# Decoder layer on one core: spectra turned, channel sums moved to ScalarE and VectorE, the tail of the cross-attention reordered

## Chip, cores and metric

One core of one Trainium2 chip runs the whole layer in one program. The metric is the device time of that core in microseconds (us); the median over several runs is given, and one execution is also recorded by the hardware profiler. The engines are named PE (TensorE), DVE (VectorE), ACT (ScalarE), POOL (GpSimd) and SP (SyncE, which here only issues DMAs).

## What is computed

A decoder layer with a norm behind each of three sublayers, for x of (B=4, T=512, C=128):

```
x = layernorm(x + causal_attention(x))               # 8 query heads of 16, one key and one value head
x = layernorm(x + autocorrelation(x, context))       # context of 77 rows, padded to 512
x = layernorm(x + quantised_gated_ffn(x))            # 4-bit weights, 16-bit activations, inner size 384

def autocorrelation(x, context):
    q, k, v = x @ Wq + bq, context @ Wk + bk, context @ Wv + bv      # k and v padded with zero rows
    qf, kf = rfft(q over time), rfft(k over time)
    corr = irfft(qf.real * kf.real - 1j * qf.imag * kf.imag)
    weights, delay = top_k(mean of corr over channels, 12)
    rolled = [v rolled by d for d in delay]
    return sum(softmax(weights) * rolled) @ Wo + bo
```

The layer norms divide by the standard deviation and have no weights. The quantised part needs the largest absolute value over the whole tensor before it can round, so each such scale is a point that all batches have to reach.

## The kernel before, in words

**The loop.** The causal attention runs as 96 units (4 batches of 24; three units make one group of heads over a set of key tiles). Batch b's 24 slots are called block b. PE computes scores (L1242, L1245) three units ahead, ACT takes exponentials (L592), POOL cuts the diagonal tiles with `select` (L536) every fourth unit, and PE multiplies with the values two units behind (`value_step`, L1264). Ahead of them PE and DVE find the row maxima of a coming half block: PE's products (L1286) are reduced by DVE's custom instruction (L832), the parts combined (L843), turned on PE, copied by ACT to `mrow` (L628) and put by SP into the rows of the stacked queries (`max_rows`, L416). The queries are stacked in three parts of reduced precision: ACT and DVE make the first two, POOL the third (`q_third`, L491), and SP sends each part out and back (L390, L400, `bounce`). All side work hangs in tables by slot: `PE_SLOTS`, `ACT_SLOTS`, `DVE_SLOTS`, `POOL_SLOTS` and the ONCE tables name which job is issued before which unit. An engine takes its instructions in that order, and SP's queue is one written list as well.

**Side jobs of a block.** The previous batch's heads are turned (`heads_out`, `attn_turn`, L1343, L1348) and projected (`attn_proj`), DVE takes the statistics, POOL makes 1/sqrt (`inv_std`, L497 to L509: add epsilon, power, and two steps for a shift), ACT normalises (L671), POOL folds the time axis into an even and an odd half (`fold_halves`) and adds the output bias to the residual (`add_bo`). Then PE takes the spectrum (`freq`, L1299): channels on the output's partitions, 512 frequencies along the columns, in 8 instructions of 256. DVE multiplies it with the context's spectrum `zT` (L908) and PE sums over channels by a product with a column of ones (`freq_sum`, L1357), which ACT copies to `spec`. `weights` (L981) are seven DVE steps that quantise the FFN's weights.

**The tail.** After the loop the last batch goes the same way, and the delays are found in two groups, batches 0 to 2 and batch 3: PE's inverse (L1389, odd and even part in two halves of one bank), DVE's sum and difference (`inverse_sums`, L989), the twelve largest (`largest_delays`, `delay_weights`), ACT's exponential, DVE's sum, its reciprocal (L1048) and three scaled writes of a wrapped row (to L1057), SP's store and a strided load back (`shift`, 80 rows, each one later by a step). PE multiplies these with the context's values `vo` (`delayed`, L1451), onto the residual. The second norms follow: DVE's statistics, POOL's chain (L497, L502, L509), ACT's normalisation (L743, DVE for the last batch), DVE's largest value (L1069). Warm-up matmuls on constants (L1221) stand between PE's steps.

**The end.** After the last of the FFN's scales, ACT rounds (L804) in pieces, DVE applies signs (L1190), POOL scales the down projection's weights `wT` (L569), PE multiplies (L1530), and the third norms go through DVE's statistics (L849), POOL (L497 to L509, the last batch in halves, L577), ACT or DVE (L1210), and out.

## Time and profile before

| what | value |
|---|---|
| median of 3 runs | 242.17 us (240.88 to 243.04) |
| profiled execution: time, its span | 241.56 us, 239.8 us |
| PE busy | 194.9 us (81% of the span) |
| DVE busy | 180.3 us (75%) |
| ACT busy | 150.2 us (63%) |
| POOL busy | 80.5 us (34%) |

The span runs from the first to the last recorded instruction; 1.76 us of the execution lie around it. A timeline's times count from the span's start. A row gives the start, the duration, the engine, the line of the kernel and the operation with its output and inputs; names such as `early_p` are buffers that several tiles share in turn. "x8" means that eight instructions of one kind stand in the row, and the bracket at the end says how long the engine idled before it and which instruction released it.

### The profile page before, as it was taken

To read this page: it belongs to the slowest core of one execution; us is meant where nothing else is said; L and a number is where in the kernel's file an instruction comes from. 1 tells how busy PE (TensorE), PEld (TensorE's weight loads), DVE (VectorE), ACT (ScalarE), POOL (GpSimd) and SP (SyncE) were. 2 spreads that over 40 slices of the span, in tenths; PEclk is the share of its full clock that TensorE was granted. 3 is DMA by queue.
4 is the path that set the end of the run, shared out by engine and by line. 5 is a ranking of instruction groups with operands and counts; after the bars stand their busy time and mean duration, and the time that the engine had idled before them with its cause. 6 is when DMAs were issued, how large, how long until landed. Compare 5 with 4: busy or idle time off the path is not lost.

```text
span 239.8 us, 3677 instructions
## 1 busy us (share of the span) xinstructions
PE 194.9 (81%) x1126; PEld 102.9 (43%) x1126; DVE 180.3 (75%) x587; ACT 150.2 (63%) x260; POOL 80.5 (34%) x119
## 2 busy tenths in 40 slices
PE   7788699889997999799959998787899452594970
PEld 2343133435553556355525644553344211242960
DVE  6597995798589676968441288976778999798972
ACT  2642744768668656857874210155998999999643
POOL 5002111214245711572187040083001599102184
PEclk9997957999999999999998999999999896569998
DMA  3906411830055100000000000210000000000015
GB/s 82 290 29 143 117 50 53 167 128 0 2 113 114 64 5 0 5 4 2 3 0 0 0 0 4 82 27 5 0 0 0 0 0 0 0 0 0 3 35 141
DMA packets 7380, 10.01 MB, mean 42 GB/s; under 512 B 1033, under 2 KB 5213, under 8 KB 7073
## 3 DMA queue, kind: packets, MB, share of 16 engines
q1 hardware_dynamic: 7105, 9.70, 15.6%
q8 instruction: 9, 0.15, 0.3%
q10 hardware_dynamic: 256, 0.08, 0.2%
q14 instruction: 10, 0.08, 0.1%
HBM read 7.45 MB, written 2.24 MB: 40 GB/s over the span
## 4 chain that ended last, share of the span: by engine, by line
PE 45%; DVE 32%; issue 11%; POOL 8%; ACT 3%; POOLq 0%; DVEq 0%
PE ps L1264 8%; PE ps L1286 6%; DVE masked L832 6%; PE ps L1508 5%; POOL rstd L502 4%; PE ps L1242 3%; DVE early_q L1131 3%; PE ps L1299 3%; DVE amax L1126 3%; DVE stats L849 2%; ACT early_x L804 2%; PE ps L1310 2%; PE ps L1245 2%; POOL veps L497 2%; PE ps L1353 2%
## 5 line engine op out<-in xcount | busy, mean ns | idle before, releaser
L832 DVE CUSTOM_DVE_ANT_0 masked<-ps,maskf 128x128 bf16<-128x128 f32 (+3 forms) x128 | 57.1, 487 | 17.0 <-PE ps L1286 16.5
L592 ACT ACTIVATE early_p<-ps 128x384 f32<-128x384 f32 (+1 forms) x96 | 47.7, 524 | 22.2 <-PE ps L1242 13.1
L1286 PE MATMUL ps<-kstack,early_q 96*128 96x128 bf16 (+3 forms) x128 | 34.2, 325 | 7.8 <-DVE mpos L832 6.8
L536 POOL TENSOR_SCALAR_AFFINE_SELECT early_p<-early_p 128x512 f32<-128x512 f32 (+1 forms) x24 | 19.0, 794 | 56.2 <-ACT early_p L592 56.2
L1508 PE MATMUL ps<-early_z,wT 128*128 128x512 f32 x48 | 23.0, 636 | 4.0 <-ACT early_p L758 3.1
L1264 PE MATMUL ps<-early_p,vaug 128*32 128x512 f32 (+3 forms) x256 | 23.2, 458 | 2.0 <-POOL early_p L536 2.0
L1242 PE MATMUL ps<-early_q,kstack 99*128 99x512 bf16 (+1 forms) x64 | 22.3, 364 | 0.7 <-ACT early_q L692 0.4
L1286 PEld LDWEIGHTS ps<-kstack,early_q 96*128 96x128 bf16 x128 | 11.4, 105 | 24.6 <-DVE mpos L832 17.8
L1221 PE MATMUL ps<-warm 128*128 128x512 bf16 x69 | 18.9, 407 | 1.5 <-DVE warm L918 1.5
L497 POOL TENSOR_SCALAR veps<-mv 128x4 f32<-128x4 f32 x11 | 4.3, 395 | 36.2 <-DVE mv L852 35.8
L1508 PEld LDWEIGHTS ps<-early_z,wT 128*128 128x128 f32 x48 | 9.2, 199 | 16.8 <-issue 8.4
L567 POOL TENSOR_TENSOR early_p<-early_p,x1b 128x512 f32<-128x512 f32 x6 | 8.3, 1396 | 23.5 <-DVE amax L1126 23.5
L1489 PE MATMUL ps<-ident,amax 128*128 128x128 f32 x10 | 2.9, 385 | 11.9 <-DVE amax L1091 11.9
L1530 PE MATMUL ps<-wT,early_p 128*128 128x128 f32 x96 | 11.0, 276 | 1.3 <-POOL wT L569 1.3
L502 POOL TENSOR_TENSOR rstd<-veps,half 128x4 f32<-128x4 f32 x10 | 11.5, 1146 | 0.8
L1530 PEld LDWEIGHTS ps<-wT,early_p 128*128 128x128 f32 x96 | 10.8, 192 | 1.8 <-POOL wT L569 1.8
L1242 PEld LDWEIGHTS ps<-early_q,kstack 99*128 99x128 bf16 x64 | 6.4, 100 | 11.1 <-ACT early_p L592 5.7
L1221 PEld LDWEIGHTS ps<-warm 128*128 128x128 bf16 x69 | 7.1, 105 | 9.0 <-issue 2.7
L832 DVE DVE_READ_ACCUMULATOR2_ANT mpos<- 128x1 f32 x128 | 10.6, 83 | 0.0
L849 DVE BATCH_NORM_STATS2 stats<-ps 128x6 f32<-128x128 f32 x36 | 7.9, 280 | 2.9 <-PE ps L1353 2.7
L1245 PE MATMUL ps<-early_q,kstack 99*128 99x256 bf16 x32 | 9.7, 306 | 0.5 <-ACT early_p L592 0.5
L743 ACT ACTIVATE early_xT<-ps,shiftn,rstd 128x128 f32<-128x128 f32 x13 | 5.0, 457 | 8.2 <-POOL shiftn L509 8.2
(195 smaller groups left out, 420.9 us busy)
## 6 DMA issues: line engine op xcount, KB each, us to landing
early_q<-q_parts SPq DMA_DIRECT2D x18, 128.0 KB, 4.0
q_parts<-q SPq DMA_DIRECT2D x9, 128.0 KB, 1.7
early_xT<-in_xT_dram SPq DMA_DIRECT2D x4, 256.0 KB, 3.5
out_dram<-early_z SPq DMA_DIRECT2D x3, 256.0 KB, 2.3
wraw<-in_ffn_dram SPq DMA_DIRECT2D x1, 576.0 KB, 4.1
...
```

What stands on the lines that cost most here:

```text
L502: ins = g.tensor_tensor(rstd[:, n], veps[:, :], half[:, :], ALU.pow)
L536: g.affine_select(out=v, in_=v, compare_op=ALU.is_ge, fill=0.0, base=0, pattern=pattern, channel_multiplier=-1).then_inc(probs_ready, 1)
L592: s.activation(probs[:, n % RING, 0:w], ps[:, n % AHEAD, 0:w], ACT.Exp, scale=SCALE).then_inc(exp_done, 1)
L832: ins = v.tensor_tensor_reduce(masked[m % 2][:, j * w:(j + 1) * w], ps[:, 3 + m % 2, j * w:(j + 1) * w], maskf[:, T - w:T], 1.0, LOWEST, A ...
L849: ins = v.bn_stats(stats[:, n % 2, t, :], z[t])
L1221: mm(ps[:, bank, :], warm[:, 0:P], warm[:, :], start=True, stop=True)
L1242: last = mm(sc[:, 0:T - P * kind], k[0:NM, P * kind:P * (kind + 1)], q[0:NM, h, P * kind:T], start=True, stop=True)
L1245: mm(sc[:, 0:2 * P], k[0:NM, 2 * P:3 * P], q[0:NM, h, 2 * P:T], start=True, stop=True)
L1264: last = mm(heads[32 * hh:32 * hh + 32, P * j:T], va[:, j, :], pt, start=(j == 0), stop=(j == 3))
L1286: last = mm(o, qstack[b % 3][0:NS, h0 + h, P * t:P * (t + 1)], kstack[b % 3][0:NS, 0:w], start=True, stop=True)
L1508: mm(ps[:, k % HRING, :], wT[:, k // (B * NI), kk % NI, :], xq[:, kk // NI, :], start=True, stop=True)\
L1530: last = mm(down(b, t, t + 1), up[:, b, i * T + P * t:i * T + P * (t + 1)], wT[:, 2, i, :], start=False, stop=(i == NI - 1 and (t == NT - ...
```

## The change

It does the following.

- **Warm-ups in slots 0 to 4:** seven warm-up matmuls of 512 columns, where there were none.
- **Spectra turned.** `freq` now has frequencies on the output's partitions and channels along the columns: 16 instructions of 128 columns (8 f32 matmuls) for 8 of 256. `ctx_z` is turned likewise (4 matmuls of 128 for one of 512) and `zT` becomes `zf`.
- **Channel sums.** `freq_sum` leaves PE. For batches 0 and 1 ACT sums the four pieces of the product with an accumulated output, in slots 1, 2, 4 and 5 of two blocks later; for batches 2 and 3 DVE's product becomes four `tensor_tensor_reduce` with the sum accumulated into `spec`. A new job `ctx_dc` (slot 35) makes the constant term of frequency 0 for all batches at once.
- **Slots.** DVE's `weights` steps stand at 73, 74, 75, 76, 78, 79, 81 instead of 74 to 88; POOL's `q_third` goes from before `inv_std` in slot 11 to slot 12, `add_bo` from 19 to 20, `add_bp` from 20 to 8.
- **Tail order.** PE puts x into the projection's bank first, and the first inverse goes around the last projection. Each inverse is split: the odd half goes into its own bank with its own signal, the even half follows. DVE's `largest_delays` of group 0 stand between the last first-norm statistics and its normalisation, its `delay_weights` before the last spectrum's product.
- **Undivided weights.** The row of exponentials of the chosen delays is written reversed straight to `wrap` (SP stores it twice), and goes out undivided. DVE's reciprocal goes through a diagonal, PE's product with ones (`weight_sum`) and ACT's copy to a column, by which ACT scales `vo` of each batch; `delayed` waits for that.
- **Norms.** For the second and third norms POOL only makes `rstd`; DVE makes the shift in one instruction (`shift_of`), and its statistics, shifts and maxima are interleaved. The last third norm goes through POOL in one piece.
- **wT** is scaled by ACT, ahead of the rounded pieces, instead of POOL.

```diff
@@ tables
 PE_SLOTS = {
-    2: [("freq_sum", -2)],
-PE_ONCE = {... 30: [("ctx_z", 0)], 54: ...
+PE_ONCE = {... 30: [("ctx_z", 0)], 35: [("ctx_dc",)], 54: ...
 ACT_SLOTS = {
-    3: [("freq_sum", -2)],
+    1: [("freq_sum", -2, 0)],
+    2: [("freq_sum", -2, 1)],
+    4: [("freq_sum", -2, 2)],
+    5: [("freq_sum", -2, 3)],
-DVE_ONCE = ... {n: [("weights", i)] for i, n in enumerate((74, 76, 78, 80, 82, 86, 88))}
+DVE_ONCE = ... {n: [("weights", i)] for i, n in enumerate((73, 74, 75, 76, 78, 79, 81))}
 POOL_SLOTS = {
-    11: [("q_third", 2), ("inv_std", -1)],
+    8: [("add_bp", 0)],
+    11: [("inv_std", -1)],
+    12: [("q_third", 2)],
     18: [("fold", -1)],
-    19: [("add_bo", -1)],
-    20: [("add_bp", 0)],
+    20: [("add_bo", -1)],
-TAIL_JOBS = [("freq_sum", B - 2), ("heads_out", B - 1, 1), ("attn_turn", B - 1), ("attn_proj", B - 1), ("inverse", 0), ("freq", B - 1),
-             ("freq_sum", B - 1), ("inverse", 1)]
+TAIL_JOBS = [("heads_out", B - 1, 1), ("attn_turn", B - 1), ("inverse", 0), ("attn_proj", B - 1), ("freq", B - 1), ("inverse", 1),
+             ("weight_sum", 0), ("weight_sum", 1)]
@@ POOL, inv_std
                 ins = g.tensor_tensor(rstd[:, n], veps[:, :], half[:, :], ALU.pow)
-                if n == 2 * B - 1:
+                if n >= B:
                     ins.then_inc(rstd_last, 1)
-                    pool.wait_ge(rstd_last, 1)
-                else:
-                    link(ins)
+                    return
+                link(ins)
@@ ACT
+            def channel_sum(b, f):
...
+                c = slice(P * f, P * (f + 1))
+                if f == 0:
+                    ins = s.activation(summed[:, c], prod[:, c], ACT.Identity, bias=dcq[:, b:b + 1], accum_out=spec[:, f, b:b + 1])
+                else:
+                    ins = s.activation(summed[:, c], prod[:, c], ACT.Copy, accum_out=spec[:, f, b:b + 1])
+                ins.then_inc(spec_made, 1)
...
+                elif kind == "weight_sum":
...
+                    s.activation(wcol[:, bs[0]:bs[-1] + 1], src[:, 0:len(bs)], ACT.Copy).then_inc(wcol_made, 1)
+                    act.wait_ge(wcol_made, job[1] + 1)
+                    for b in bs:
+                        s.activation(vo[:, b], vo[:, b], ACT.Copy, scale=wcol[0:SHIFT_ROWS, b:b + 1]).then_inc(vo_scaled, 1)
...
             act.wait_ge(scales_o, 1)
+            s.activation(wT[:, 2], wT[:, 2], ACT.Copy, scale=col(SO)).then_inc(wd_made, 1)
@@ DVE
+            def shift_of(n):
+
+                dve.wait_ge(rstd_last, n - B + 1)
+                v.scalar_tensor_tensor(shiftn[:, n], mv[:, n, :, 0], -1.0, rstd[:, n], ALU.mult, ALU.mult).then_inc(rstd_made, 1)
...
-                    v.tensor_tensor(prod[:, :], src, zT[:, b, :], ALU.mult).then_inc(freed(job), 1)
+                    if b < B - 2:
+                        v.tensor_tensor(prod[:, :], src, zf[:, b].rearrange("p f c -> p (f c)"), ALU.mult).then_inc(freed(job), 1)
+                    else:
+                        for f in range(NT):
+                            ins = v.tensor_tensor_reduce(prod[:, P * f:P * (f + 1)], src[:, P * f:P * (f + 1)], zf[:, b, f, :], 1.0,
+                                                         dc[:, b:b + 1] if f == 0 else 0.0, ALU.mult, ALU.add,
+                                                         accum_out=spec[:, f, b:b + 1])
...
+            def finish_weights(g):
...
+                back = bass.AP(tensor=a.tensor, offset=a.offset + T - 1, ap=[a.ap[0], [-1, T]])
+                v.scalar_tensor_tensor(back, corr3[0:n, :], LOWEST, ecorr[0:n, :], ALU.is_equal, ALU.mult,
+                                       accum_out=wsum[0:n, :]).then_inc(wrap_made, 1)
+                dve.wait_ge(wrap_made, g + 1)
+                link(v.reciprocal(wrec[0:n, :], wsum[0:n, :]))
+                v.tensor_scalar(wdiag[0:n, 0:n], ident[0:n, 0:n], wrec[0:n, 0:1], None, ALU.mult).then_inc(wdiag_made, 1)
...
+            second_stats(0)
+            second_stats(1)
+            shift_of(B)
+            second_stats(2)
+            shift_of(B + 1)
+            largest_x2(0)
+            shift_of(B + 2)
+            second_stats(B - 1)
             largest_x2(1)
-            largest_x2(2)
             n = 2 * B - 1
+            shift_of(n)
...
             signed(len(SIGN_PIECES) - 1)
+            shift_of(2 * B)
             third_norm(1)
             third_norm(2)
+            shift_of(2 * B + 1)
             third_norm(B - 1, range(NHALF))
+            shift_of(2 * B + 2)
             third_norm(B - 1, range(NHALF, NT))
@@ PE, loop
+                if n < LAG + STEP - 1:
+                    warm_up(5, 2 if n < 2 else 1)
                 if n >= LAG and (n - LAG) % STEP == STEP - 1:
                     value_step((n - LAG) // STEP)
@@ PE, tail
-            side(spectrum_sum)
+            put(bank(projected), x[:, B - 1])
             side(heads_2)
-            put(bank(projected), x[:, B - 1])
+            inverse_odd(first_inverse)
             side(turned)
+            side(first_inverse)
+            side(projected)
             residual(0)
-            side(projected)
-            side(first_inverse)
             residual(1)
             residual(2)
+            done(pe, first_inverse)
             warm_up(5, 4)
             freq(spectrum, range(NT))
-            warm_up(5, 1)
-            side(last_sum)
+            warm_up(5, 4)
+            inverse_odd(last_inverse)
             side(last_inverse)
+            warm_up(5, 4)
+            done(pe, last_inverse)
             residual(B - 1)
+            side(first_weights)
             warm_up(5, 10)
...
-            warm_up(5, 7)
+            side(last_weights)
+            warm_up(5, 4)
             delayed(B - 1)
```

## Rows read from the trace of the kernel before

**Rows 1.** The page, part 4: the chain of waits, shares by engine

```profile
PE 45%; DVE 32%; issue 11%; POOL 8%; ACT 3%; POOLq 0%; DVEq 0%
```

**Rows 2.** Windows: us; busy us (instructions) per engine; PE's granted clock; DMA share; GB/s

```profile
25.90:29.40 3.50, 1.96 (x7) 0.42 (x6) 3.47 (x13) 2.41 (x5) 0.65 (x1) 0.97 0.43 115
29.40:35.60 6.20, 5.67 (x21) 1.84 (x21) 5.88 (x26) 2.60 (x6) 0.64 (x1) 0.50 0.22 83
35.60:39.50 3.90, 3.90 (x18) 1.70 (x18) 1.97 (x10) 1.19 (x3) 0.00 (x0) 0.51 0.25 70
138.50:142.30 3.80, 3.34 (x12) 1.16 (x10) 3.18 (x10) 0.00 (x0) 1.28 (x2) 1.00 0.00 0
153.83:154.81 0.98, 0.98 (x10) 0.94 (x10) 0.94 (x5) 0.00 (x0) 0.00 (x0) 1.00 0.00 0
```

**Rows 3.** Timeline of block 1: start, us, engine, line, operation, [idle before, releaser]

```profile
67.72 1.16 POOL L491 TENSOR_TENSOR q<-qrest,q 128x512 bf16<-128x512 f32 x1 [1.27 <-ACT q L681]
...
72.97 0.65 POOL L536 TENSOR_SCALAR_AFFINE_SELECT early_p<-early_p 128x512 f32<-128x512 f32 x1
...
75.01 0.74 SPq L416 DMA_DIRECT2D early_q<-mrow  x1
...
78.86 0.38 PE L1242 MATMUL ps<-early_q,kstack 99*128 99x512 bf16 x1
```

**Rows 4.** Timeline, start of block 3

```profile
108.71 0.81 PE L1357 MATMUL ps<-ones,prod 128*128 128x1 f32 x6
...
109.31 0.17 DVE L843 TENSOR_TENSOR mparts<-mrest,mparts 128x16 bf16<-128x16 f32 x1
...
110.12 0.57 ACT L628 ACTIVATE mrow<-ps 12x512 bf16<-12x512 f32 x1
...
113.76 0.39 PE L1348 MATMUL ps<-ident,attn 128*128 128x128 f32 x2
```

**Rows 5.** Timeline, middle of block 3

```profile
120.49 1.36 DVE L981 TENSOR_TENSOR early_w<-early_w,wscl 128x1152 f32<-128x1152 f32 x1
...
120.62 2.13 POOL L502 TENSOR_TENSOR rstd<-veps,half 128x4 f32<-128x4 f32 x1
...
124.02 0.64 PE L1264 MATMUL ps<-early_p,vaug 128*32 128x512 f32 x4 [1.97 <-POOL early_p L536]
```

**Rows 6.** Groups by line and form: xcount, busy us, mean ns, idle

```profile
L832 DVE CUSTOM_DVE_ANT_0 masked<-ps,maskf 128x128 bf16<-128x128 f32 x32 | 7.4, 287 | 0.0
...
L671 ACT ACTIVATE early<-z,shiftn,rstd 128x128 f32<-128x128 f32 x12 | 5.2, 480 | 1.8 <-POOL shiftn L509 1.8
...
L804 ACT ACTIVATE early_x<-early_q,scl 128x384 int16<-128x384 f32 x1 | 0.6, 614 | 0.3 <-DVE scl L1104 0.3
```

**Rows 7.** Timeline of the tail

```profile
144.31 0.69 DVE L908 TENSOR_TENSOR prod<-ps,early_z 128x512 f32<-128x512 f32 x1 [0.44 <-DVE corr L1036]
...
146.71 1.89 PE L1389 MATMUL ps<-early_x,spec 128*1 128x256 f32 x8 [0.31 <-issue]
...
148.63 0.41 DVE L989 COPY codd<-ps 1x256 f32<-1x256 f32 x1 [0.34 <-PE ps L1389]
...
153.34 1.16 PE L1451 MATMUL ps<-vo,shift 80*128 80x128 f32 x8 [1.52 <-DMA shift<-wrapped_weights]
...
158.45 1.04 POOL L502 TENSOR_TENSOR rstd<-veps,half 128x4 f32<-128x4 f32 x1
...
160.48 1.03 POOL L502 TENSOR_TENSOR rstd<-veps,half 128x4 f32<-128x4 f32 x1
...
165.36 0.69 DVE L1069 TENSOR_REDUCE amax<-early_xT 128x1 f32<-128x512 f32 x1
```

**Rows 8.** Timeline of the end

```profile
224.17 1.76 DVE L1190 TENSOR_TENSOR early_p<-early_x,early 128x1536 f32<-128x1536 int16 x1 [0.31 <-ACT early_x L804]
...
227.23 1.64 POOL L497 TENSOR_SCALAR veps<-mv 128x4 f32<-128x4 f32 x1 [6.17 <-DVE mv L852]
...
236.81 0.73 DVE L1210 TENSOR_SCALAR early_z<-ps,mv,rstd 128x128 f32<-128x128 f32 x2 [0.29 <-POOL rstd L577]
```

More of the change, by code:

```diff
@@ L636, in side @@
                     s.activation(attnT[:, :], src, ACT.Copy).then_inc(freed(job), 1)
-                elif kind == "freq_sum":
+                elif kind == "ctx_dc":
                     landed(act, job)
-                    s.activation(spec[:, :, job[1]], src[:, 0:NT], ACT.Copy).then_inc(freed(job), 1)
+                    s.activation(dcq[:, :], src[:, 0:B], ACT.Copy, scale=1.0 / C)
+                    s.activation(dc[:, :], src[:, 0:B], ACT.Copy).then_inc(freed(job), 1)
                 elif kind == "ctx_vT":
@@ L1294, in freq, with inverse_half, inverse_odd @@
                 for t in tiles:
-                    odd, half = divmod(t, NHALF)
-                    if half == 0:
+                    odd = t // NHALF
+                    if t % NHALF == 0:
                         pe.wait_ge(fold_made, 2 * job[1] + odd + 1)
-                    f = slice(odd * TH, (odd + 1) * TH)
-                    last = mm(bank(job)[:, f], fold[:, odd, half, :], dft[:, half, f], start=(half == 0), stop=(half == NHALF - 1))
+                    f = slice(P * t, P * (t + 1))
+                    for half in range(NHALF):
+                        last = mm(bank(job)[:, f], dft[:, half, f], fold[:, odd, half, :], start=(half == 0), stop=(half == NHALF - 1))
                 if t == NT - 1:
                     last.then_inc(misc_filled, 1)
+            def inverse_half(job, odd):
+                bs = DELAY_GROUPS[job[1]]
+                for half in range(NHALF):
+                    f = NHALF * odd + half
+                    out = ps[:, 3, :] if odd else bank(job)
+                    last = mm(out[0:len(bs), odd * TH:(odd + 1) * TH], spec[:, f, bs[0]:bs[-1] + 1], idft[:, f, :],
+                              start=(half == 0), stop=(half == NHALF - 1))
+                return last
+            def inverse_odd(job):
+                if job[1] > 0:
+                    done(pe, ("inverse", job[1] - 1))
+                done(pe, ("freq", DELAY_GROUPS[job[1]][-1]))
+                pe.wait_ge(smax_read, NMAX * HALVES)
+                pe.wait_ge(spec_made, NT * (B - 2))
+                pe.wait_ge(s_idft, 16)
+                inverse_half(job, 1).then_inc(odd_filled, 1)
             def side(job):
@@ L1377, in side @@
                     pe.wait_ge(s_dft0, 16)
-                    last = mm(misc, kq[:, job[1], :], dft[0:S2, 0, :], start=True, stop=True)
+                    for f in range(NT):
+                        last = mm(misc[:, P * f:P * (f + 1)], dft[0:S2, 0, P * f:P * (f + 1)], kq[:, job[1], :], start=True, stop=True)
                 elif kind == "ctx_vo":
@@ L1383, in side @@
                 elif kind == "inverse":
-                    bs = DELAY_GROUPS[job[1]]
-                    done(pe, ("freq_sum", bs[-1]))
-                    pe.wait_ge(s_idft, 16)
-                    for f in range(NT):
-                        odd, half = divmod(f, NHALF)
-                        last = mm(misc[0:len(bs), odd * TH:(odd + 1) * TH], spec[:, f, bs[0]:bs[-1] + 1], idft[:, f, :],
-                                  start=(half == 0), stop=(half == NHALF - 1))
+                    last = inverse_half(job, 0)
                 last.then_inc(misc_filled, 1)
```

162 lines of the change are left out of this document (87 added, 75 removed).

## Prediction, made before the changed kernel was run

> **What bounds the kernel now.** I read the page's chain of waits first: TensorE (PE) and VectorE (DVE) hold 45% and 32% of it, GpSimd (POOL) 8%, ScalarE (ACT) 3% [rows 1]. So no engine bounds alone, and each stage has to be read by itself. Third, the timeline around every moved step, engine by engine: who is early, who is late, and by how much [rows 3 to 5, 7, 8]. Last, the prices by form [rows 6].
>
> **Start (slots 0 to 4).** Seven warm-up matmuls of 512 columns go in, at most 0.38 us each (the score's row of that width [rows 3]). They stand where DVE bounds, so they are costed at nothing; that cover is DVE's 5.88 of 6.2 us, and without it they cost up to 2.7 us. If they hold the clock, the 3.9 us of pure PE work from 35.6 to 39.5 halve; less what DVE then has to do itself, I take **-1.6** (bounds 0 and -1.95).
>
> **Spectra turned.** A spectrum goes from 8 f32 matmul instructions of 256 columns to 16 of 128, the context's from 2 of 512 to 8 of 128. The streamed columns stay the same. Eight of 256 took 1.89 us [rows 7]; eight of 128 took 1.16 [rows 7] and four 0.60 [rows 4], so by 0.14 each sixteen would take 2.28. As the columns are the same I take 0; bounds 0 and +0.4 for the one spectrum on the path. The new job ctx_dc is 8 one-column instructions on PE and two tiny copies on ACT at slot 35; by the six one-column instructions in 0.81 [rows 4] it is 1.0 us. Behind it PE idles for DVE's maxima, so I take **+0.1** (bounds 0 and +1.0).
>
> **q_third, one slot later.** In block 1 it ran on POOL at 67.72 for 1.16 us. Now it stands behind inv_std(0), which waits for DVE's statistics, and behind the next selection, which ended at 73.62 [rows 3]: it ends at 74.8 or later, 5.9 us late. Behind its store SP holds two loads of the second part, the load of the third and then the max rows of the next half (issued at 75.01). The third's load waits for the store to land, so I let the max rows go out at 77.4, 2.4 late, and land near 79.5 (an estimate: 2.1 us later). PE wants them for the score at 78.86 [rows 3] and works without a gap there. **+0.7** (bounds 0 and +2.0). The same move in block 0 hides: those loads are wanted a block later.
>
> **Channel sums on ACT.** Out go, twice, PE's products with the ones column and ACT's copy; in come eight ACT instructions of 128 columns with an accumulated output, which the trace does not show. Nearest: 0.48 us for a 128x128 ACTIVATE with two pointers [rows 6]. Bounds for four: 0.92 (DVE's cut pieces of 128 columns, 32 in 7.4 us, 0.23 apart [rows 6]) and 2.3 (four times the 0.57 of an eviction [rows 4]); I take 1.9, since the first row has engine and size. In block 2 ACT has room, but DVE's maxima bound PE: **-0.1**. In block 3 the removed PE work ends at 109.52, and the next thing on PE is max_rows, which waits for DVE's 109.48 [rows 4]. So the removal frees nothing there. ACT works nearly without a gap; two of its pieces stand ahead of the eviction at 110.12, whose bank the transpose behind it needs: about **+0.4** (bounds -0.1 and +0.8). DVE now has four weight steps, not two, ahead of heads_out (the size of the 1.36 of [rows 5], and a reciprocal): 1.35 us late, done near 113.5, and PE wants it at 113.76 [rows 4]; costed at nothing, with PE 0.4 late as the cover, and without that at most +0.3.
>
> The Trainium skill (VectorE: DVE Perf Modes, "The TRN2 errata — SBUF-src ops pay a fixed extra latency per instruction") speaks against such cutting: each instruction that reads SBUF pays a fixed latency, so many small tiles pay it many times. By its ScalarE line a 128-column piece is about 0.29 us (an estimate), four 1.2, and block 3 would lose about 0.1 instead of 0.4. For DVE the trace hardly bears it out: 0.23 us from piece to piece [rows 6]. For ACT's summing form no run here shows it yet.
>
> **POOL's rstd in block 3.** It took 2.13 us at 120.62 while DVE's last weight step ran from 120.49 for 1.36 [rows 5]; undisturbed it takes 1.04 [rows 7]. PE idled 1.97 us for the selection behind it [rows 5]. The weight steps now end by about 116.4, so pow and the small step before it give back 1.45 us, and PE's clock need not fall after that idling: **-1.6** (bounds -0.5 and -2.5). add_bo goes behind the last selection, add_bp is long done: no more than this.
>
> The Trainium skill (GPSIMD Engine Reference, "1. Specifications") says that GpSimd shares its SBUF interfaces with VectorE and contends with Vector instructions that have two SBUF inputs; the trace agrees (2.13 against 1.04). By that rule the earlier weight steps also slow two selections in block 3, by up to 1.4 us; PE waits for no selection but the one at 124.02, so that is hidden. Had it been false, block 3 would give back nothing, and the sum would be 1.6 higher.
>
> **Tail.** PE takes x in first, then heads_out (0.6 earlier), then half an inverse. The last projection still lands as before, and the first group's maxima fill DVE's wait for POOL; folding and spectrum come as before. The product becomes four pieces, 4 x 0.23 = 0.92 against 0.69 [rows 6, 7]; from 144.31 it ends at 145.2 instead of 145.0. From there, before: sums, copy, whole inverse until 146.71 + 1.89, copy of the odd half until 148.63 + 0.41 = 149.04, then the addition [rows 7]. Now the two halves of the inverse follow the product, 145.2 + 0.1 + 1.89 = 147.2, the copy beside the second: 1.85 earlier. Of what comes behind, the division and three scalings go, DVE's 0.98 from 153.83 to 154.81 [rows 2]: the last weights leave **2.8 us earlier**. But DVE's statistics of the last batch now stand behind shift_of for batch 2, which waits for POOL. Group 0's matmuls, now at 153.34 [rows 7], start 1.7 earlier, not 2.2 as their weights do: vo's scaling on ACT stands behind the second exponential, and ten warm-ups behind that; the scaling of the last vo also holds the first normalise, 0.5. Then POOL runs three times 0.3 + 1.04 = 1.35 (2.03 before, the spacing of [rows 7]): by these steps statistics(3) run 158.95 to 160.2, rstd is there at 161.6, the normalised tile at 162.9, and two maxima of 0.69 end at 164.3 against 165.36 + 0.69 = 166.05. **-1.7** (bounds -1.0 and -2.8).
>
> **End.** ACT takes the scaling of wT, which POOL did, ahead of its six roundings: at the form's 0.6 us [rows 6], overlapped, 0.5. DVE already waited 0.31 for them [rows 8], so its products are 0.5 late. The third norms: POOL's first small step took 1.64 us beside DVE's last product, of the 1.76 of [rows 8], and will again. That was hidden on DVE; now shift_of(8) waits for it on DVE, and behind it statistics 1 and 2, then shift_of(9), half of batch 3, shift_of(10), the other half. Worked through with 1.35 on POOL for each norm, the last rstd ends at 237.15 and y at 238.65, against 236.81 + 0.73 = 237.54: **+1.1** (bounds +0.2, with POOL not held up, and +1.6).
>
> **Sum.** -1.6 + 0.1 + 0.7 - 0.1 + 0.4 - 1.6 - 1.7 + 1.1 = -2.7. The profiled execution took 241.56 (span 239.8 and 1.76 around it): 238.9. The median of the runs is 242.17, 0.6 above it; halfway gives **239.2**.
>
> **Rivals.** (1) The clock falls at the start all the same: two warm-ups stand ahead of the fall, five behind it. No gain, and up to 1.5 lost (five at twice 0.38, less DVE's cover): 240.8 to 242.3. For it: PE still idles for DVE there; against: PE's busy share rises. (2) Slower than before: PE has no work from about 140.5 to 142.1 (residuals and four warm-ups are done, the folding is not), where it now idles 0.5 in 3.8 [rows 2]. Before 142.1 it is then as little busy as it was before the fall at 29.4 (1.96 of 3.5). At half clock the spectrum loses 1.95, the warm-ups that hold up the inverse 0.75, the inverse 1.9: +4.6, 243.8. It decides from 2.9 on, that is when the low clock reaches the inverse's first half. Against it: the clock was full through this whole stretch before. (3) The new waits do not form: rows in time, ACT's pieces cheap, POOL not held up at the end: 239.2 - 0.7 - 0.4 - 0.9 = 237.2. (4) The change only shifts waits: the gain in the tail is taken back by shift_of on DVE in both norms: 240.9.
>
> **How the numbers follow.** Forecast 0.46 (238.2 to 240.2), rival 1 0.18, rival 2 0.12, rival 3 0.16, rival 4 0.08. The range leaves out most of rival 2 and the far end of rival 3: 236.5 to 242.5; the forecast's own is 238.2 to 240.2. This measurement can tell about 1% from no change: faster means below 239.75, slower above 244.6. Faster: four fifths of the forecast, all of rival 3, a little of 4: 0.54. Slower: the far half of rival 2: 0.07. Between them 0.39.
>
> **What would show it.** Right: a full clock from 29 to 40; POOL's rstd in block 3 near 1.05; last weights nearly 3 us earlier but the maxima of x2 less than 2; DVE idle before shift_of in the third norms; the end after the last scales longer by 1. Wrong: a low clock near 142; a score in block 2 with no wait for max rows; ACT pieces far from 0.48; a tail gain of 3 kept whole.

## The result and the profile after

The changed kernel takes 238.43 us (237.91 to 238.98), the kernel before, run beside it, 241.56: a ratio of 0.986 (0.982 to 0.990), 3.1 us less. The profiled execution has a span of 236.5 us against 239.8, and a mean granted clock of 0.933 against 0.924. The busy times of PE (192.6 us), DVE (180.2) and ACT (152.9) moved by less than 3 us, POOL's (74.9) fell by 5.6.

What it is made of is read from marks that both kernels pass: POOL's selection of a group of heads (L536 before, L544 after), the last value step, the last step of the largest value of x2, the last of the FFN's scales, the last tile of y. The timeline of before at these marks (the last tile of y is in [rows 8]):

```profile
65.35 1.10 POOL L536 TENSOR_SCALAR_AFFINE_SELECT early_p<-early_p 128x1024 f32<-128x1024 f32 x1 [4.71 <-ACT early_p L592]
...
83.49 0.64 POOL L536 TENSOR_SCALAR_AFFINE_SELECT early_p<-early_p 128x512 f32<-128x512 f32 x1 [1.57 <-ACT early_p L592]
...
100.56 0.64 POOL L536 TENSOR_SCALAR_AFFINE_SELECT early_p<-early_p 128x512 f32<-128x512 f32 x1 [1.19 <-ACT early_p L592]
...
115.71 1.10 POOL L536 TENSOR_SCALAR_AFFINE_SELECT early_p<-early_p 128x1024 f32<-128x1024 f32 x1 [3.33 <-ACT early_p L592]
...
124.71 0.64 POOL L536 TENSOR_SCALAR_AFFINE_SELECT early_p<-early_p 128x512 f32<-128x512 f32 x1 [0.75 <-ACT early_p L592]
...
131.14 0.86 PE L1264 MATMUL ps<-early_p,vaug 128*32 128x256 f32 x16
...
166.09 0.16 DVE L1091 TENSOR_REDUCE amax<-amax 128x1 f32<-128x4 f32 x1
...
219.38 0.16 DVE L1104 TENSOR_TENSOR scl<-scl 128x1 f32<-128x1 f32 x1
```

The same marks in the timeline of after:

```profile
63.33 1.10 POOL L544 TENSOR_SCALAR_AFFINE_SELECT early_p<-early_p 128x1024 f32<-128x1024 f32 x1 [4.74 <-ACT early_p L592]
...
83.29 0.64 POOL L544 TENSOR_SCALAR_AFFINE_SELECT early_p<-early_p 128x512 f32<-128x512 f32 x1 [3.46 <-ACT early_p L592]
...
100.31 0.64 POOL L544 TENSOR_SCALAR_AFFINE_SELECT early_p<-early_p 128x512 f32<-128x512 f32 x1 [1.19 <-ACT early_p L592]
...
115.70 1.30 POOL L544 TENSOR_SCALAR_AFFINE_SELECT early_p<-early_p 128x1024 f32<-128x1024 f32 x1 [2.65 <-ACT early_p L592]
...
123.21 0.64 POOL L544 TENSOR_SCALAR_AFFINE_SELECT early_p<-early_p 128x512 f32<-128x512 f32 x1 [0.75 <-ACT early_p L592]
...
129.03 0.86 PE L1316 MATMUL ps<-early_p,vaug 128*32 128x256 f32 x16
...
161.78 0.16 DVE L1140 TENSOR_REDUCE amax<-amax 128x1 f32<-128x4 f32 x1
...
215.07 0.16 DVE L1153 TENSOR_TENSOR scl<-scl 128x1 f32<-128x1 f32 x1
...
232.87 1.37 DVE L1262 TENSOR_SCALAR early_z<-ps,mv,rstd 128x128 f32<-128x128 f32 x4 [1.47 <-POOL rstd L511]
```

Each stage is the time from one mark to the next; the last column is the forecast's sum over that stage.

| stage | what lies in it | before | after | change | forecast |
|---|---|---|---|---|---|
| 1, to the selection at 65.35 | start, warm-ups | 65.35 | 63.33 | -2.02 | -1.6 |
| 2, to 83.49 | ctx_dc, q_third | 18.14 | 19.96 | +1.82 | +0.8 |
| 3, to 100.56 | sums of block 2 | 17.07 | 17.02 | -0.05 | -0.1 |
| 4, to 115.71 | sums of block 3 | 15.15 | 15.39 | +0.24 | +0.4 |
| 5 and 6, to 132.00 | POOL's power, clock | 16.29 | 14.19 | -2.10 | -1.6 |
| 7, to 166.09 | tail | 34.09 | 31.89 | -2.20 | -1.7 |
| 8, to 219.38 | FFN, not changed | 53.29 | 53.29 | 0 | 0 |
| 9, to the last y | the end | 18.16 | 19.17 | +1.01 | +1.1 |
| sum | | 237.54 | 234.24 | -3.30 | -2.7 |

**Stage 1.** The windows of after, in the columns of [rows 2]: the clock still falls, but it is up again from 31 on, where before it was down until 39.5.

```profile
27.60:31.00 3.40, 3.39 (x10) 1.41 (x11) 2.87 (x9) 0.49 (x1) 0.65 (x1) 0.52 0.83 222
31.00:34.00 3.00, 2.49 (x17) 1.14 (x15) 2.52 (x10) 1.38 (x3) 0.00 (x0) 1.00 0.02 7
34.00:39.50 5.50, 5.02 (x38) 1.87 (x35) 4.42 (x24) 3.48 (x8) 2.08 (x3) 1.00 0.16 50
```

**Stage 2.** The timeline of after, beside [rows 3]: ctx_dc holds PE from 67.66 (after 0.38 of waiting for its bank); q_third stands at 71.59 instead of 67.72; the max rows go out at 74.84, though ACT had them 1.24 earlier (its eviction, at 73.03 for 0.57); and PE's score waits 1.11 for them. In between, at 72.49, PE waits 0.31 for DVE's maxima.

```profile
67.66 1.05 PE L1431 MATMUL ps<-bqT,kf 128*128 128x1 f32 x8 [0.38 <-DVE z L927]
...
71.59 1.16 POOL L498 TENSOR_TENSOR q<-qrest,q 128x512 bf16<-128x512 f32 x1
...
72.49 0.39 PE L1338 MATMUL ps<-kstack,early_q 96*128 96x256 bf16 x2 [0.31 <-DVE mpos L855]
...
74.84 0.74 SPq L421 DMA_DIRECT2D early_q<-mrow  x1
...
78.62 0.38 PE L1294 MATMUL ps<-early_q,kstack 99*128 99x512 bf16 x1 [1.11 <-DMA early_q<-mrow]
```

In before the same product waited longer for the maxima:

```profile
74.01 0.39 PE L1286 MATMUL ps<-kstack,early_q 96*128 96x256 bf16 x2 [1.05 <-DVE mpos L832]
```

**Stages 4 and 5.** In the timeline of after, beside [rows 4, 5], ACT's pieces stand between its exponentials, one 0.29 us ahead of the next instruction, and the eviction of the max rows comes as late as before (110.08, in a loop that was 0.25 ahead). POOL's power takes 1.05 instead of 2.13, and PE waits 0.44 for the selection behind it instead of 1.97.

```profile
109.05 0.31 ACT L685 ACTIVATE summed<-prod 128x128 f32<-128x128 f32 x1
109.25 0.20 ACT L685 ACTIVATION_READ_ACCUMULATOR summed<-prod 128x1 f32 x1
109.34 0.87 ACT L592 ACTIVATE early_p<-ps 128x384 f32<-128x384 f32 x2
110.08 0.57 ACT L628 ACTIVATE mrow<-ps 12x512 bf16<-12x512 f32 x1
...
120.20 1.05 POOL L511 TENSOR_TENSOR rstd<-veps,half 128x4 f32<-128x4 f32 x1
...
122.51 1.07 PE L1316 MATMUL ps<-early_p,vaug 128*32 128x512 f32 x8 [0.44 <-POOL early_p L544]
```

**Stages 7 and 9.** The timeline of the tail and of the end of after, beside [rows 7, 8]: group 0's matmuls at 149.62, the last weights out at 149.68, the last batch's statistics at 156.67 behind three shifts; at the end, DVE stops 1.23 us for its first shift.

```profile
149.00 0.68 DVE L1080 SCALAR_TENSOR_TENSOR wrap<-corr,ecorr 1x512 f32<-1x512 f32 x1
...
149.62 1.16 PE L1530 MATMUL ps<-vo,shift 80*128 80x128 f32 x8
...
156.67 0.88 DVE L872 BATCH_NORM_STATS2 stats<-ps 128x6 f32<-128x128 f32 x4
...
160.48 1.27 DVE L1111 TENSOR_REDUCE amax<-early_xT 128x1 f32<-128x512 f32 x2
...
215.26 0.61 ACT L831 ACTIVATE wT<-wT,scl 128x384 f32<-128x384 f32 x1 [0.25 <-DVE scl L1153]
...
220.36 1.76 DVE L1239 TENSOR_TENSOR early_p<-early_x,early 128x1536 f32<-128x1536 int16 x1 [0.42 <-ACT early_x L826]
...
223.42 1.64 POOL L506 TENSOR_SCALAR veps<-mv 128x4 f32<-128x4 f32 x1 [22.94 <-DVE mv L875]
...
226.20 0.16 DVE L881 SCALAR_TENSOR_TENSOR shiftn<-mv,rstd 128x4 f32<-128x4 f32 x1 [1.23 <-POOL rstd L511]
```

### The profile page after: what moved, and what is told of

It is laid out like the page before. It is cut to its first block, busy times and chain, and to the rows that moved or that the text cites. A ratio compares the mean times of both kernels' runs of the same rounds, so it can differ in the third digit from the quotient of the medians.

```text
span 236.5 us, 3800 instructions
## 1 busy us (share of the span) xinstructions
PE 192.6 (81%) x1165; PEld 106.2 (45%) x1165; DVE 180.2 (76%) x602; ACT 152.9 (65%) x281; POOL 74.9 (32%) x102
## 4 chain that ended last, share of the span: by engine, by line
PE 38%; DVE 33%; issue 10%; POOL 7%; DMA 5%; ACT 4%; POOLq 0%; DVEq 0%; SPq 0%; ACTq 0%
PE ps L1316 6%; DVE masked L855 6%; PE ps L1593 6%; PE ps L1338 5%; POOL rstd L511 4%; DVE early_q L1180 3%; DVE stats L872 3%; PE ps L1352 3%; DVE amax L1175 3%; PE ps L1294 3%; PE ps L1383 2%; ACT early_x L826 2%; PE ps L1273 2%; POOL veps L506 2%; PE ps L1426 2%
## 5 line engine op out<-in xcount | busy, mean ns | idle before, releaser
L544 POOL TENSOR_SCALAR_AFFINE_SELECT early_p<-early_p 128x512 f32<-128x512 f32 (+1 forms) x24 | 19.9, 829 | 58.3 <-ACT early_p L592 58.3
L1338 PE MATMUL ps<-kstack,early_q 96*128 96x128 bf16 (+3 forms) x128 | 31.8, 306 | 7.8 <-DVE mpos L855 7.0
L1273 PE MATMUL ps<-warm 128*128 128x512 bf16 x80 | 23.1, 413 | 1.5 <-DVE warm L956 1.5
L1316 PE MATMUL ps<-early_p,vaug 128*32 128x512 f32 (+3 forms) x256 | 22.2, 442 | 0.4 <-POOL early_p L544 0.4
L1615 PE MATMUL ps<-wT,early_p 128*128 128x128 f32 x96 | 13.6, 314 | 0.8 <-DVE early_p L1239 0.8
L1615 PEld LDWEIGHTS ps<-wT,early_p 128*128 128x128 f32 x96 | 13.4, 230 | 1.5 <-ACT wT L831 1.5
L1273 PEld LDWEIGHTS ps<-warm 128*128 128x128 bf16 x80 | 7.9, 103 | 9.4 <-issue 2.7
L1352 PE MATMUL ps<-fold,early_x 128*128 128x128 f32 x64 | 9.1, 279 | 1.4 <-DVE fold L1097 1.4
L1175 DVE TENSOR_REDUCE amax<-early_q 128x1 f32<-128x512 f32 x12 | 7.4, 678 | 3.4 <-ACT early_q L780 3.4
L753 ACT ACTIVATE ecorr<-corr,ntop 3x512 f32<-3x512 f32 (+1 forms) x2 | 1.4, 720 | 13.2 <-DVE ntop L1062 13.2
```

The lines of the kernel that those rows point to most:

```text
L544: g.affine_select(out=v, in_=v, compare_op=ALU.is_ge, fill=0.0, base=0, pattern=pattern, channel_multiplier=-1).then_inc(probs_ready, 1)
L1175: return v.tensor_reduce(amax[:, row, kk:kk + 1], hid[:, kk // NI, (kk % NI) * T:(kk % NI + 1) * T], AX.X, ALU.max, apply_absolute_value=True)
L1273: mm(ps[:, bank, :], warm[:, 0:P], warm[:, :], start=True, stop=True)
L1316: last = mm(heads[32 * hh:32 * hh + 32, P * j:T], va[:, j, :], pt, start=(j == 0), stop=(j == 3))
L1338: last = mm(o, qstack[b % 3][0:NS, h0 + h, P * t:P * (t + 1)], kstack[b % 3][0:NS, 0:w], start=True, stop=True)
L1352: last = mm(bank(job)[:, f], dft[:, half, f], fold[:, odd, half, :], start=(half == 0), stop=(half == NHALF - 1))
```

## The experiments

Each is the changed kernel with the edit shown (one starts from the kernel before). Times carry a scatter of about half a per cent from one execution to the next, so most verdicts rest on the stages of the profile, read at the marks above; stage 5 here ends at 124.71, stage 6 at 132.00.

| run | median us | ratio to before (95%) | 1 | 2 | 3 | 4 | 5 | 6 | 7 | 8 | 9 |
|---|---|---|---|---|---|---|---|---|---|---|---|
| before | 240.99 to 242.33 | 1 | 65.35 | 18.14 | 17.07 | 15.15 | 9.00 | 7.29 | 34.09 | 53.29 | 18.16 |
| after | 238.43 | 0.986 (0.982 to 0.990) | 63.33 | 19.96 | 17.02 | 15.39 | 7.51 | 6.68 | 31.89 | 53.29 | 19.17 |
| e1 | 240.28 | 0.993 (0.990 to 0.997) | 65.83 | 20.21 | 17.01 | 15.39 | 7.51 | 6.68 | 31.86 | 53.29 | 19.17 |
| e2 | 238.42 | 0.985 (0.981 to 0.990) | 63.43 | 20.21 | 17.02 | 15.39 | 7.51 | 6.68 | 31.98 | 53.30 | 19.18 |
| e3 | 238.32 | 0.987 (0.982 to 0.991) | 64.05 | 19.67 | 17.02 | 15.39 | 7.51 | 6.68 | 31.99 | 54.11 | 19.19 |
| e4 | 237.74 | 0.985 (0.979 to 0.991) | 62.88 | 19.90 | 17.02 | 15.40 | 7.50 | 6.69 | 32.31 | 53.30 | 18.68 |
| e5 | 239.38 | 0.986 (0.977 to 0.995) | 64.03 | 19.06 | 17.02 | 15.39 | 7.50 | 6.68 | 31.83 | 54.29 | 19.18 |
| e6 | 241.77 | 0.998 (0.995 to 1.001) | 63.93 | 19.87 | 17.01 | 15.39 | 8.99 | 7.60 | 31.88 | 54.37 | 19.17 |
| e7 | 238.44 | 0.982 (0.976 to 0.988) | 63.62 | 19.06 | 17.02 | 16.96 | 7.50 | 6.68 | 31.88 | 53.31 | 18.60 |
| e8 | 238.48 | 0.982 (0.976 to 0.988) | 63.54 | 18.15 | 17.08 | 15.14 | 7.50 | 6.64 | 34.54 | 53.29 | 18.72 |
| e9 | 236.17 | 0.977 (0.970 to 0.984) | 64.43 | 18.20 | 17.02 | 15.17 | 7.50 | 6.68 | 31.91 | 53.31 | 18.80 |
| e10 | 239.19 | 0.988 (0.984 to 0.993) | 63.88 | 20.05 | 17.01 | 15.39 | 7.51 | 6.68 | 32.38 | 53.28 | 19.18 |
| e11 | 238.64 | 0.988 (0.981 to 0.995) | 63.00 | 19.76 | 17.02 | 15.39 | 7.51 | 6.68 | 31.96 | 53.61 | 19.18 |

**e1, without the warm-ups in slots 0 to 4.**

```diff
-                if n < LAG + STEP - 1:
-                    warm_up(5, 2 if n < 2 else 1)
```

> The changed kernel without its seven warm-up matmuls in slots 0 to 4. Theory: they hold PE's clock at its upper level from 30 on, and the 2.05 us by which the loop then runs earlier (the selection at 39.85 of before, 38.06 of after; the next ones 2.05 apart) are theirs. Then the low clock is back from about 29 to 39, every step behind it is 2.0 us later, and the time is 238.4 + 2.0 = 240.4. Rival: the earlier add_bp and the other slots of POOL and ACT made the start faster and the clock followed: no difference, 238.4, with a full clock from 30 on.

240.28 us; stage 1 took 65.83. A window of its profile shows why, PE at its lower level in all of it:

```profile
34.00:39.50 5.50, 5.29 (x26) 2.10 (x25) 3.54 (x21) 2.36 (x6) 0.64 (x1) 0.50 0.16 50
```

So the start's gain is the warm-ups', by the clock. Over the eleven profiles that have them (after, e2 to e11) stage 1 took 62.88 to 64.43, 63.65 on average, and 65.35 and 65.83 in the two without: 1.9 us. The spread comes from where the clock falls first. In before, e1, e3, e5, e6, e9 and e10 it fell once already between 19 and 23, in the others not. The window from 19 to 23 of before, of e3 and of after:

```profile
19.00:23.00 4.00, 4.00 (x12) 1.75 (x13) 2.37 (x9) 0.68 (x2) 1.38 (x2) 0.58 0.69 143
```

```profile
19.00:23.00 4.00, 3.80 (x11) 1.72 (x12) 2.45 (x10) 0.91 (x3) 1.38 (x2) 0.57 0.71 146
```

```profile
19.00:23.00 4.00, 3.16 (x30) 1.42 (x31) 3.52 (x17) 1.15 (x3) 1.38 (x2) 1.00 0.64 133
```

The first of the seven warm-ups starts at 27.90 in after, too late to bear on that fall. Of the profiles with the early fall, the five with warm-ups took 64.06 on average and the two without 65.59. Like for like the warm-ups are worth 1.5 us; the rest of the 2.02 is that after's profile happened to have no early fall and before's had one.

**e2, q_third ahead of inv_std again; e3, ctx_dc in slot 43; e5, both.**

```diff
 POOL_SLOTS = {                                   # e2, e5
-    11: [("inv_std", -1)],
-    12: [("q_third", 2)],
+    11: [("q_third", 2), ("inv_std", -1)],
-PE_ONCE = {... 35: [("ctx_dc",)], ...            # e3, e5
+PE_ONCE = {... 43: [("ctx_dc",)], ...
```

> The changed kernel with q_third back in slot 11, ahead of inv_std. Theory: q_third's place holds SP's queue (the max rows of block 2 go out 1.24 us after ACT made them) and with it PE's score at 78.62, which waited 1.27 us longer than its order asks for. PE's wait for those max rows (1.11) goes away and the time is 238.4 - 1.25 = 237.15. Rival: the 1.9 us lost in that stretch are ctx_dc's, which stops PE 0.88 us at 67.3 for its bank, and DVE's maxima behind it: then the time stays at 238.4 and PE waits as long for DVE instead.

> The changed kernel with ctx_dc in slot 43 instead of 35, on a bank that has long been read. Theory: alone it changes nothing that can be measured (238.4, within 0.2), because the max rows of block 2 still come from SP at the same time and PE waits 0.55 us longer for them (1.65 instead of 1.11). Rival: ctx_dc's stop of PE was on the path of its own, and the time falls by 0.55 to 1.4, to 237.0 to 237.9.

> Both edits of the two runs before in one: q_third back ahead of inv_std in slot 11, ctx_dc in slot 43. Theory: the two losses cover each other in block 2 (with ctx_dc in slot 35 PE stops 1.3 us near 68 and its clock fell there in three of the four profiles that have it so; with q_third late PE waits for max rows), so that each alone gives nothing (238.42 and 238.32) and both together give back all of the 1.85 us that the changed kernel lost between 64 and 83: 238.4 - 1.85 = 236.55, with no fall of the clock near 70 and no wait for max rows. Rival: something else holds block 2, and the time stays within 0.5 of 238.4.

e2 gave nothing (238.42), as its rival had it, but not for the rival's reason. PE's wait for the max rows is gone from e2's list of waits; instead the clock fell behind ctx_dc's stop. The window from 68.8 to 72.0 of e2, and then of after:

```profile
68.80:72.00 3.20, 3.20 (x10) 1.30 (x10) 1.63 (x10) 1.25 (x4) 2.34 (x5) 0.50 0.71 123
```

```profile
68.80:72.00 3.20, 3.20 (x33) 1.65 (x31) 2.69 (x14) 2.48 (x7) 2.74 (x6) 1.00 0.01 0
```

The clock also fell there in e1, e4, e6, e10 and e11, all with ctx_dc in slot 35, and in none of e3, e5, e7, e8 and e9, which have it elsewhere or not at all. Where q_third is late the fall costs nothing that shows (19.76 to 20.21, 19.96 on average, against 19.96 without it), since PE waits for the max rows anyway. e3 took 19.67, so ctx_dc's place alone is worth little, as expected, but not as the theory had it: PE's wait for the max rows did not grow to 1.65, it shrank to 0.47, because ctx_dc's work (76.52 to 77.52 in e3) now lies ahead of it:

```profile
79.05 0.38 PE L1294 MATMUL ps<-early_q,kstack 99*128 99x512 bf16 x1 [0.47 <-DMA early_q<-mrow]
```

That score starts 15.00 behind the stage's first mark in e3, 15.29 in after and 13.51 in before. The late max rows thus hold PE by 1.5 to 1.8 wherever ctx_dc stands. With both edits, e5 took 19.06: 0.90 of the 1.82 came back, not all, and the expectation of 1.85 was wrong. What was left over is in e5's timeline: ctx_dc itself, in a stretch where PE has no gap.

```profile
76.50 1.00 PE L1430 MATMUL ps<-bqT,kf 128*128 128x1 f32 x8
```

e5's time shows none of its 0.9: at the start of the FFN (window 162.0 to 165.5) its clock was 0.56, where after had 1.00, and stage 8 took 54.29 instead of 53.29.

**e4, the third norms as before; e7, this with e5's two edits and wT scaled by POOL.**

```diff
 # POOL makes the shift for norms 8 to 10, the last norm in two halves; on DVE:
-            shift_of(2 * B)
             third_norm(1)
             third_norm(2)
-            shift_of(2 * B + 1)
             third_norm(B - 1, range(NHALF))
-            shift_of(2 * B + 2)
 # e7 too: on ACT
-            s.activation(wT[:, 2], wT[:, 2], ACT.Copy, scale=col(SO)).then_inc(wd_made, 1)
```

> The changed kernel with the third norms as before: POOL makes the shifts, the last norm goes through POOL in halves, DVE doesn't stop for a shift. wT stays with ACT. Theory: from the last scales to the end the changed kernel takes 1.02 us longer (18.98 against 17.96), 0.5 of it ACT's scaling and 0.5 to 0.6 DVE's waits for POOL before its shifts; without these waits the time is 238.4 - 0.55 = 237.85. Rival 1: the whole 1.0 is the third norms' (237.4). Rival 2: it is all ACT's scaling ahead of the rounded pieces, and nothing changes (238.4).

> The changed kernel with four parts taken back or moved: q_third ahead of inv_std, ctx_dc in slot 43, the third norms as before with their shifts on POOL, wT scaled by POOL. Theory: -1.85 in block 2, -0.5 by the third norms (as the run with these alone showed in its profile: 18.68 us from the last scales to the end, 19.17 with the change), -0.5 by wT, which comes to all of the 1.0 that the end lost: 238.4 - 2.85 = 235.55, and 18.2 us from the last scales to the end. Rival: wT on ACT is not what costs the other 0.5, or its gain on PE (which starts 0.3 earlier) is lost again: 236.1.

e4's stage 9 took 18.68 and after's 19.17: 0.49 is the shifts', as expected. The clock does not explain it: with the shifts on DVE the stage takes 19.17 to 19.19 in every profile, at the lower level (after) and at the full clock (e10, 19.18). The other 0.5 is wT's scaling: before, which has e4's third norms and wT on POOL, took 18.16, and both ran the first 6 us at the full clock (0.52). And in e7 the third of DVE's long products starts as early as before, 4.78 us behind the last step of the scales (220.81 - 216.03; before 224.17 - 219.38 = 4.79; after 220.36 - 215.07 = 5.29).

```profile
220.81 1.76 DVE L1245 TENSOR_TENSOR early_p<-early_x,early 128x1536 f32<-128x1536 int16 x1 [0.30 <-ACT early_x L833]
```

e7's stage 9 took 18.60 all the same, since PE ran the first 6 us of it at the lower level and DVE waited 0.37, 1.20 and 0.56 for its products. So did e8, whose end is before's, with 18.72. The first 6 us of stage 9 in before, e4, after and e8:

```profile
219.38:225.38 6.00, 4.69 (x40) 4.27 (x39) 5.62 (x8) 5.80 (x6) 1.41 (x1) 1.00 0.01 3
```

```profile
215.00:221.00 6.00, 4.80 (x39) 4.22 (x38) 5.16 (x8) 5.80 (x7) 0.00 (x0) 1.00 0.02 4
```

```profile
215.07:221.07 6.00, 5.19 (x23) 4.61 (x22) 5.17 (x8) 5.81 (x7) 0.00 (x0) 0.51 0.01 1
```

```profile
215.88:221.88 6.00, 5.13 (x22) 4.28 (x21) 5.62 (x8) 5.81 (x6) 1.40 (x1) 0.50 0.01 3
```

So the end's 1.01 holds against a before at the full clock; with the clock at its lower level in both (after against e8) the change loses 0.45 there. e7's clock fell once more, in stage 4 (0.57 from 99 to 103), 1.57 us. So the time was 238.44 where 235.55 was expected.

**e6, the weights' steps in their slots of before.**

```diff
-{n: [("weights", i)] for i, n in enumerate((73, 74, 75, 76, 78, 79, 81))}
+{n: [("weights", i)] for i, n in enumerate((74, 76, 78, 80, 82, 86, 88))}
```

> The changed kernel with the weights' steps in their slots of before (74, 76, 78, 80, 82, 86, 88). Theory: POOL's power in block 3 runs again beside DVE's last step and takes 2.13 instead of 1.05 us, PE waits near 2 us for the selection behind it, its clock falls for some 3 us, and the loop ends 1.5 + 0.6 later: 238.4 + 2.1 = 240.5. Rival 1: the step beside it doesn't slow POOL (power 1.05 in both), the gain in block 3 has to do with the sums taken off PE, and the time stays at 238.4. Rival 2: POOL is held up, but PE's clock stays up: 238.4 + 1.5 = 239.9.

241.77 us, a ratio of 0.998: the gain is gone. Stages 5 and 6 took 2.40 longer than in after (2.1 expected), and the timeline shows the theory's chain; the clock was 0.53 from 124.6 to 128.2. The rest of what e6's profile lost has to do with the clock elsewhere: 0.60 in stage 1, by the early fall, and 1.08 in stage 8 (0.61 from 165.0 to 168.5).

```profile
120.97 1.36 DVE L1019 TENSOR_TENSOR early_w<-early_w,wscl 128x1152 f32<-128x1152 f32 x1
121.11 2.13 POOL L511 TENSOR_TENSOR rstd<-veps,half 128x4 f32<-128x4 f32 x1
...
124.50 1.71 PE L1316 MATMUL ps<-early_p,vaug 128*32 128x512 f32 x8 [1.93 <-POOL early_p L544]
```

**e8, the kernel before with the warm-ups of slots 0 to 4 and the early weights' steps alone.**

```diff
+                if n < LAG + STEP - 1:
+                    warm_up(5, 2 if n < 2 else 1)
-enumerate((74, 76, 78, 80, 82, 86, 88))
+enumerate((73, 74, 75, 76, 78, 79, 81))
```

> The kernel before with only two parts of the change: the seven warm-up matmuls in slots 0 to 4 and the weights' steps at 73 to 81. Theory: these two are worth 2.05 and 2.1 us, and nothing of block 2's loss comes with them, so that they alone give 241.8 - 4.1 = 237.7 (about 0.983 of before), as much as the whole change. Rival: they work only with the turned spectra and the sums off PE (more room on PE in each block): then at most one of them shows, and the time is 239.7 to 241.8.

238.48 us, ratio 0.982: two edits of a line or two do as much as the whole change. Its loop ends at 128.05, 3.95 earlier than before. In its tail, which is before's, the clock fell (0.51 from 144 to 147); stage 7 took 34.54. Some 0.8 of the 3.95 is that e8's profile has no early fall (stage 1 takes 63.30 on average in the profiles with warm-ups and without that fall, 64.06 with it).

**e9, as e7, with ctx_dc in slot 49 and ACT's sums in slots 4 to 7.**

```diff
-PE_ONCE = {... 43: [("ctx_dc",)], ...
+PE_ONCE = {... 49: [("ctx_dc",)], ...
-    1: [("freq_sum", -2, 0)],
-    2: [("freq_sum", -2, 1)],
-    4: [("freq_sum", -2, 2)],
-    5: [("freq_sum", -2, 3)],
+    4: [("freq_sum", -2, 0)],
+    5: [("freq_sum", -2, 1)],
+    6: [("freq_sum", -2, 2)],
+    7: [("freq_sum", -2, 3)],
```

> As the run with four parts back, and ctx_dc in slot 49, where PE waits for DVE's maxima, with ACT's sums in slots 4 to 7. Theory: ctx_dc costs its 0.9 us of PE wherever PE has no gap; from the selection of slot 64.0 to that of 83.1 that run took 19.06 us, the kernel before 18.14, and this one takes 18.15 too. The loop then ends at 128.1 in a profile without a fall of the clock in it (129.9 with the change), and with 31.9, 53.3 and 18.2 for tail, middle and end its time is 235.6; with one fall of PE's clock on the way (they cost 1.0 to 1.5 in the runs so far) 237. Rival: PE isn't the bound there, ctx_dc costs nothing and the 0.9 us come from elsewhere: 19.06 again, and 238.4.

236.17 us, ratio 0.977 (0.970 to 0.984), the best of all. Stage 2 took 18.20 (expected 18.15), so ctx_dc did cost 0.86 of PE in e5 and e7. In slot 49, where PE waits for DVE's maxima, it costs nothing (stages 2 and 3 as in before), though it takes as long:

```profile
81.87 0.95 PE L1435 MATMUL ps<-bqT,kf 128*128 128x1 f32 x8
```

Stage 4 took 15.17: behind the max rows' eviction instead of ahead of it, ACT's sums are free. That two things moved at once from e7 to e9 doesn't blur this: ctx_dc (81.87) lies in stage 2, which ends at 82.63, and ACT's sums start behind it, at 85.74. 235.6 was expected without a fall of the clock and 237 with one; e9's profile has the early fall (stage 1, 64.43) and the lower level at the start of stage 9 (18.80).

**e10, the second norms as before.**

```diff
-            shift_of(B)             # and of B + 1, B + 2; POOL makes the shifts
```

> The changed kernel with the second norms as before: POOL makes the shifts (2.03 us per norm), DVE's statistics don't wait for them. Theory 1 (the prediction's): the shorter chain on POOL, 1.5 instead of 2.03 per norm, gives back what the shifts on DVE cost and a little: POOL's chain would start at 152.2 as now and run 8.05 us, and the largest of x2 would be ready at 162.1, 0.4 later than now; 238.8. Rival: the norms' part is worth most of the 2.2 us that the tail gained, and the time is 239.5 to 240.4.

Stage 7 took 32.38 against 31.89: the norms' part of the tail is worth 0.49 (0.4 expected). Seven other profiles with after's tail took 31.83 to 31.99; in e4 (32.31) group 0's shifted rows landed 0.4 later. The weights and the inverse get the rest by difference, 34.09 - 32.38 = 1.71; no run takes them back by themselves. The time, 239.19, doesn't tell it from the scatter.

**e11, without the four warm-ups ahead of the last spectrum.**

```diff
             done(pe, first_inverse)
-            warm_up(5, 4)
             freq(spectrum, range(NT))
```

> The changed kernel without the four warm-up matmuls that stand between the residuals and the last spectrum. PE then has nothing to do from 136.3 to 139.8 instead of 1.4 us of it. Theory (the prediction's second rival): its clock falls and the spectrum, the inverse and the warm-ups between them run at half clock: up to 4.6 us, 240 to 243. Rival: the clock stays up, and the time is 238.4; or the fall comes and goes before the inverse, and costs 1.0 to 2.0.

Nothing happened: 238.64 us, stage 7 31.96, and the clock stayed up though PE was busy for 0.71 of 3.0 us:

```profile
136.30:139.30 3.00, 0.71 (x2) 0.03 (x1) 2.90 (x10) 0.72 (x1) 1.00 (x1) 1.00 0.00 0
```

## Why the prediction was right, step by step

The forecast was 239.2 with a range of 236.5 to 242.5, and 238.43 was measured. The terms came out with the right sign, all of them. The sum was 0.6 short: three gains (start, power, tail) were sized 1.4 too small together and one loss (stage 2) 1.0 too small. That these nearly cancel is luck, and so is part of the start's gain. (One row of [rows 4], at 113.76, shows two of the four instructions whose 0.60 us the text names, and that of [rows 5] at 124.02 four of eight; no term hangs on this.)

- **Start, -1.6.** Right, and shown by e1. 1.9 on average and 2.02 in the profile look like the bound of 1.95 reached; like for like it was 1.5, and the rest is the early fall, from 19 to 23, which the prediction did not look at.
- **Spectra turned, 0.** Right: stage 4 has a whole spectrum in it, and with ACT's sums out of the way (e9) it took 15.17 against 15.15.
- **ctx_dc, +0.1.** A step that failed. PE's wait for DVE's maxima behind it did hide a part, as was told: it shrank from 1.05 to 0.31. But ctx_dc first stopped for a bank that DVE still had to read (0.38), and the product behind that wait came 0.50 later than in before, counted from the stage's first mark (9.16 against 8.66). In slot 43, with no gap behind it, ctx_dc costs 0.86 (e7 against e9). And its stop in slot 35 was followed by a fall of the clock in six of the seven profiles that have it there; with that fall it holds stage 2 at 20.21 by itself (e2), past the upper bound of 1.0 that was worked out.
- **q_third, +0.7.** The mechanism is shown as told, through POOL, SP's queue and PE's score, but the size was wrong. The max rows went out 1.24 after ACT had them, 1.85 later than in before counted from the stage's first mark (2.4 forecast); the step that failed is the landing, estimated at 2.1, where the score started 3.78 behind the issue. By themselves the late max rows hold PE by 1.5 to 1.8 (e3, after), near the bound of 2.0. That is read from the timelines; no run has q_third late without ctx_dc.
- **Both in stage 2, +0.8.** +1.82. The two losses cover each other and do not add: ctx_dc's work passes while the max rows are still on their way. Taking back one alone gives 0.29 (e3) or, with the fall of the clock, nothing (e2); q_third's with ctx_dc in slot 43 gives 0.61 (e3 against e5), both give 0.90 (e5), and ctx_dc in slot 49 gives the last 0.86 (e9).
- **ACT's sums, -0.1 and +0.4.** -0.05 and +0.24. A piece takes 0.29 and the first 0.40 (with a pointer and a read of the accumulator beside the next instruction): four make 1.28, not the 1.9 taken from a form with two pointers. The estimate worked out there from the Trainium skill (VectorE: DVE Perf Modes, "The TRN2 errata — SBUF-src ops pay a fixed extra latency per instruction"), 1.2 for four, was nearer. The place of the loss, ahead of the eviction of the max rows, was right: e9 moved them behind it and lost nothing.
- **POOL's power, -1.6.** -2.10, of which 1.49 is the selection (1.08 by the power and 0.41 by the small step before it) and 0.61 the clock, which stayed up behind it (1.00, against 0.50 from 124.85 to 128.2 before). e6 shows both. The rule of the Trainium skill that was named (GPSIMD Engine Reference, "1. Specifications") agrees again: 2.13 us beside a DVE instruction with two SBUF inputs, 1.05 without.
- **Tail, -1.7.** -2.20. Counted from the end of the loop, the last weights leave 3.0 earlier (forecast 2.8), group 0's matmuls start 1.6 earlier (1.7), and the last statistics start at +26.8, the last rstd is there at +29.5 (forecast 158.95 and 161.6 less 132.0: 27.0 and 29.6). The rest lies behind the last rstd: the normalised tiles are there 1.17 later, where 1.3 was counted, and the two maxima end 1.18 behind them, where 1.4 was counted. e10 shows the norms' part; the rest is argued from the timeline.
- **End, +1.1.** +1.01, with the last rstd 17.57 behind the start of the first rounding, to the hundredth what 237.15 - 219.58 gives; that it fits so closely is luck. e4 against after shows the shifts' half and e4 against before wT's. Against a before with the clock at its lower level there the loss would be 0.45 (e8).
- **The rivals.** (1) was half there: the clock did fall near 28, for 3 us instead of 10. (2), the fall near 142, did not come, not even in e11, where PE idled 2.3 us; it was likened to the window ahead of the fall at 29.4, in which PE was busier, and that likeness does not hold. (3) and (4): the new waits formed, and the tail's gain stayed.

What stays open is why the clock falls at one stop of PE and not at another: 0.71 busy in 3.0 us at 136.3 left it up, a wait of 0.38 and 1.05 of one-column matmuls at 67.66 were followed by a fall in six profiles of seven. The runs show what a fall costs (up to 1.6 us here, and nothing where PE waits anyway), not what decides it.
